# Keys and values of three cross-attentions, made inside the stages ahead of them

### What does this kernel compute?

```python
def xattn(x, context, Wq, Wk, Wv, Wo, bo):        # 16, 8, 16 and 8 heads in the four blocks
    q, k, v = x @ Wq, context @ Wk, context @ Wv  # by heads
    attn = softmax(einsum('bhid,bhjd->bhij', q, k) * scale)
    return einsum('bhij,bhjd->bhid', attn, v) @ Wo + bo
x = x + xattn0(layernorm(x), ctx); x = x + moe8(layernorm(x))
x = x + xattn1(layernorm(x), ctx); x = x + time_mixing(layernorm(x))
x = x + xattn2(layernorm(x), ctx); x = x + moe64(layernorm(x))
x = x + xattn3(layernorm(x), ctx); x = x + local_transformer(layernorm(x))
```

### Which lines change?

The setup becomes two helpers, `setup_pe` and `setup_act`, that do one product and one eviction. The first cross-attention keeps its setup. The second's 8 products go into the routing of the first mixture, ahead of the transposes back of blocks 0, 2 and 3; the third's 16 into the time mixing, four for each block; the fourth's 8 into the tail of the third cross-attention, where the last block's routing is all that is left (kind `z`). The order of products, the evictions and the number of both stay; the banks become 1 and 2, 4 and 5, 0 and 1.

```diff
-            XS.append([("li", "at", f), ("s", 0, 0), ("ml", "from", 2), ("mi", "from", 0), ("ls", "at", f), ("o", -3, 0),
+            XS.append([("li", "at", f), ("s", 0, 0), ("ml", "from", 2), ("mi", "from", 0), ("z", "from", 0),
+                       ("z", "from", 1), ("z", "from", 2), ("z", "from", 3), ("ls", "at", f), ("o", -3, 0),
...
+                    if kind == "z":
+                        if i == 2 and follow[i].get(turn - k) == NB - 1:
+                            yield kind, 0, 2 * k
+                            yield kind, 0, 2 * k + 1
+                        continue
...
+        setup_bank = [0, 1, 4, 0]
+
+        def setup_pe(pe, i, k):
+
+            c, n, nch, bank = XA[i], XA[i]["n"], chunks[i], ps[setup_bank[i] + k % 2]
+            b, part = divmod(k - nch, max(1, nch // 4))
+            if k == 0:
+                pe.wait_ge(d[n], LOADS[n])
+            if k < 2:
+                pe.wait_ge(s["xr_ev"], SLACK + sum(a[0] < i for a in xring))
+            pe.wait_ge(s["su_ev"], SLACK + SB[i] + k - 1)
+            if k < nch:
+                pe.matmul(bank[:, 0:NB * KV], wx[n + "Wk"][:, k * 128:(k + 1) * 128], ctxT[:, :],
+                          start=True, stop=True).then_inc(s["su_mm"], 1)
+            else:
+                w = min(512, c["h"] * c["dh"])
+                mm = pe.matmul(bank[0:KV, 0:w], ctxT[:, b * KV:(b + 1) * KV],
+                               wx[n + "Wv"][:, part * 512:part * 512 + w], start=True, stop=i > 0)
+                if i == 0:
+                    mm = pe.matmul(bank[0:KV, 0:w], ones[0:1, 0:KV], wx["L0bv"], start=False, stop=True)
+                mm.then_inc(s["su_mm"], 1)
+
+        def setup_act(act, i, k):
...
+            act.wait_ge(s["su_mm"], SLACK + SB[i] + k + 1)
...
+            elif k < nch:
+                for hh in range(2):
+                    lo = hh * dh
+                    dst = kbd_[n][lo:lo + dh, :, (2 * k + hh) * KV:(2 * k + hh + 1) * KV]
+                    ii = act.activation(dst, bank[lo:lo + dh, 0:NB * KV].rearrange("p (b j) -> p b j", b=NB), ACT.Copy)
+                ii.then_inc(s["su_ev"], 1)
+            else:
+                w = min(512, c["h"] * dh)
+                act.activation(vctx[:, b, part * 512:part * 512 + w], bank[0:KV, 0:w], ACT.Copy)\
+                   .then_inc(s["su_ev"], 1)
...
             pe.wait_ge(s["blk"], SLACK + NB * stage)
-            pe.wait_ge(d[n], LOADS[n])
-            for k, b, part in xsetup(i):
...
+            if clamp:
+                for k in range(setup[0]):
+                    setup_pe(pe, 0, k)
             pe.wait_ge(s["su_ev"], SLACK + SB[i] + setup[i])
...
+                elif kind == "z":
+                    setup_pe(pe, 3, k)
...
+                elif kind == "z":
+                    setup_act(act, 3, k)
...
+        route0_setup = [(0, 1, 2, 3), (), (4, 5), (6, 7)]
+
         def route0_pe(pe, stage):
...
             for b in range(NB):
+                for k in route0_setup[b]:
+                    setup_pe(pe, 1, k)
                 ln_pe_back(pe, NB * stage + b, 4 + b)
...
         def route0_act(act, stage):
             for b in range(NB):
+                for k in route0_setup[b]:
+                    setup_act(act, 1, k)
                 act.wait_ge(s["ln_back"], SLACK + NB * stage + b + 1)
...
             pe.wait_ge(s["blk"], SLACK + NB * stage)
+            pe.wait_ge(s["su_ev"], SLACK + (SB[2] if m == 0 else SB[3] + setup[3]))
             for j in range(NB):
                 pe.matmul(ps[j][:, :], zerob[:, 0:128], zerob[:, :], start=True, stop=False)
...
                 pe.matmul(ps[1][:, :], rw["k"][:, :], gsil[:, 1, :], start=True, stop=True).then_inc(s["rk_mm"], 1)
+                for k in (4 * b, 4 * b + 1):
+                    setup_pe(pe, 2, k)
                 if more:
                     pe.wait_ge(s["xn"], SLACK + B + 1)
                     ln_pe_in(pe, B + 1, x[:, block_of(b + 1)], 7)
                 pe.wait_ge(s["ksq"], SLACK + b + 1)
                 pe.wait_ge(s["rv"], SLACK + b)
                 pe.matmul(ps[2][:, :], rw["v"][:, :], hid[:, 2, :], start=True, stop=True).then_inc(s["v_mm"], 1)
+                for k in (4 * b + 2, 4 * b + 3):
+                    setup_pe(pe, 2, k)
                 if more:
                     ln_pe_back(pe, B + 1, 7)
...
                 act.activation(hid[:, 1, :], ps[1][:, :], ACT.Relu).then_inc(s["rk"], 1)
+                for k in range(4 * b, 4 * b + 4):
+                    setup_act(act, 2, k)
                 if more:
                     ln_act(act, NB * stage + b + 1, s["mixed"], 4 * b + 4)
```

More of the change, by code:

```diff
@@ L325, in xwide @@
             return xscores(n).rearrange("p a (g j) -> p a g j", g=4)
[L327 to L331, removed]
+        setup_bank = [0, 1, 4, 0]
[18 more added lines that the diff above has]
+        def setup_act(act, i, k):
+            c, n, nch, bank = XA[i], XA[i]["n"], chunks[i], ps[setup_bank[i] + k % 2]
+            dh = c["dh"]
+            b, part = divmod(k - nch, max(1, nch // 4))
+            act.wait_ge(s["su_mm"], SLACK + SB[i] + k + 1)
+            if k < nch and i == 0:
+                act.activation(kt0[:, :], bank[:, 0:NB * KV], ACT.Identity, bias=wx["L0bk"]).then_inc(s["su_ev"], 1)
+            elif k < nch:
[8 more added lines that the diff above has]
+                   .then_inc(s["su_ev"], 1)
         def xattn_pe(pe, i, stage):
@@ L455, in xattn_act @@
             act.preload_act_table_set("exp_and_others")
[L456 to L471, removed]
+            if clamp:
+                for k in range(setup[0]):
+                    setup_act(act, 0, k)
             if clamp:
```

### What does the profiler show before the change?

The page is one execution under the profiler, slowest core; times in us unless marked ns, Lnnn a source line. Parts: engine busy times, 40 slices in busy tenths (PEclk is TensorE's granted clock), DMA queues, the critical chain, the costliest instruction groups (busy, mean ns, idle before and its releaser), DMA issues. The chain is left out here.

```text
span 3287.7 us, 86965 instructions
## 1 busy us (share of the span) xinstructions
PE 3019.7 (92%) x35892; PEld 1698.5 (52%) x35892; DVE 2016.4 (61%) x3837; ACT 1569.9 (48%) x2839; POOL 1476.2 (45%) x1249
## 2 busy tenths in 40 slices
PE   6879987799999999889999999999999999999996
PEld 3444444355444444445555555555555555555554
DVE  6742235366222222467877777787778777777783
ACT  3512234355222222445666665666666566565663
POOL 5724421122444444335555445455555545445451
PEclk9989988699999999899999999999999999999998
DMA  2023300000544444001121111111211211111111
GB/s 81 1 82 123 123 8 1 1 9 17 149 122 122 122 122 106 4 23 35 29 53 35 41 28 47 48 28 36 52 41 28 50 38 35 34 48 45 30 28 34
DMA packets 66103, 169.11 MB, mean 51 GB/s; under 512 B 14386, under 2 KB 34003, under 8 KB 56883
## 3 DMA queue, kind: packets, MB, share of 16 engines
q1 hardware_dynamic: 65714, 163.56, 19.5%
HBM read 110.49 MB, written 2.69 MB: 34 GB/s over the span
## 5 line engine op out<-in xcount | busy, mean ns | idle before, releaser
L1294 POOL TENSOR_TENSOR arena<-arena 128x512 f32<-128x512 f32 x384 | 487.6, 1270 | 764.4 <-DVE arena L1237 764.4
L1182 ACT ACTIVATE arena<-ps 128x512 f32<-128x512 f32 x960 | 561.2, 595 | 317.7 <-PE ps L1022 150.7
L814 POOL TENSOR_TENSOR arena<-arena 128x512 f32<-128x512 f32 x280 | 353.9, 1264 | 408.6 <-PE ps L772 275.9
L797 DVE TENSOR_TENSOR arena<-ps,arena 128x512 f32<-128x512 f32 x280 | 193.8, 692 | 537.1 <-PE ps L766 532.5
L1015 PE MATMUL ps<-arena 128*128 128x512 f32 x768 | 409.9, 616 | 31.0 <-issue 29.9
L787 ACT ACTIVATE arena<-ps 128x512 f32<-128x512 f32 x280 | 167.2, 597 | 553.3 <-PE ps L764 553.3
L1298 POOL TENSOR_TENSOR arena<-arena,rs 128x512 f32<-128x512 f32 x384 | 400.3, 1043 | 59.3 <-DVE rs L1221 59.3
L1208 DVE TENSOR_REDUCE n<-arena 128x8 f32<-128x512 f32 x384 | 256.1, 667 | 178.3 <-ACT arena L1154 178.2
L1154 ACT ACTIVATE arena<-ps 128x512 f32<-128x512 f32 x384 | 228.8, 596 | 224.8 <-PE ps L1015 224.2
L772 PE MATMUL ps<-arena 128*128 128x512 f32 x560 | 286.9, 594 | 4.5 <-POOL arena L814 4.5
L764 PE MATMUL ps<-arena 128*128 128x512 f32 x560 | 287.5, 595 | 0.0
(11 more groups left out here) (195 smaller groups left out, 4699.6 us busy)
## 6 DMA issues: line engine op xcount, KB each, us to landing
arena<-arena SPq DMA_DIRECT2D x384, 128.0 KB, 2.5
arena<-cw_M SPq DMA_DIRECT2D x35, 768.0 KB, 5.8
arena<-cw_M SPq DMA_DIRECT2D x34, 512.0 KB, 6.0
arena<-cw_M SPq DMA_DIRECT2D x14, 1024.0 KB, 5.3
arena<-cw_M SPq DMA_DIRECT2D x43, 256.0 KB, 4.9
arena<-in_Wqkv SPq DMA_DIRECT2D x36, 256.0 KB, 3.1
arena<-in_M2gu SPq DMA_DIRECT2D x48, 128.0 KB, 2.0
arena<-in_M2dn SPq DMA_DIRECT2D x48, 64.0 KB, 2.0
```

Of the source, the lines that this page charges most:

```text
L814: pool.tensor_tensor(hid[:, st % 3, :], gup[:, st % 2, :], cwb[m][r][:, j * BT:(j + 1) * BT], ALU.mult).then_inc(s["hid"], 1)
L1182: act.activation(dst, src, ACT.Copy).then_inc(s["ring_ev"], 1)
L1294: pool.tensor_tensor(u, u, ww[:, k, :], ALU.add).then_inc(s["ad"], 1)
```

### How long did it take before?

| what | value |
| --- | --- |
| time, median of 3 runs | 3288.2 us (3286.59 to 3291.44) |
| the profiled execution's own time | 3289.36 us |
| its span in the trace | 3287.7 us |
| mean granted TensorE clock (1 is full) | 0.964 |
| busy share: TensorE, VectorE, ScalarE, GpSimd | 92%, 61%, 48%, 45% |

### What was predicted before the run?

Openings where VectorE and GpSimd wait, and the mixing's one chain through all engines, were taken as the path: 3288.2 - 44.6 + 4.5 + 18 + 3 = 3269 us. With 2 us for clock: 3267, 8 in 10 between 3255 and 3277.

### Did it help?

The kernel now needs 1.2% less time.

| | before | after |
| --- | --- | --- |
| time, median | 3287.9 us (4 runs) | 3247.24 us (4 runs, 3244.74 to 3254.40) |
| ratio, 95% interval | | 0.9878 (0.9863 to 0.9894) |
| the profiled execution's own time | 3289.36 us | 3254.40 us |
| its span | 3287.7 us | 3252.8 us |
| mean granted TensorE clock | 0.964 | 0.973 |

The account below looks back on a forecast made before the run.

Parts of the forecast that it names:

- What is removed: Three openings making keys and values, 12.31, 20.53 and 11.74 us, leave the path whole: 44.6 us saved.
- The price of the moved work: Products moved into routings and mixing, at the low clock, give back 25.5 us; 2 us off for the high clock.
- Time mixing: Four blocks of 13.26 us at clock 0.50 lengthen by about 3.5, 3.5, 6 and 5 us, 18 in all.
- both pairs of a block push its chain: In the mixing, one pair ahead of the next block's transposes and one ahead of those back delay it: 18 us.
- First routing: Key products fit TensorE's wait; value pairs of 3.2 us exceed waits of 1.70 and 0.16, gate products 4.5 us later.
- Last routing: Keys fit ScalarE's 8.13 us of waiting, but two value evictions stand ahead of the exponential: 3 us.
- The way to a slower time: Moved pairs cost their chains twice, TensorE issue and ScalarE eviction: 25.5 us become 51, time 3295 us; slower 0.03.

### Why was the prediction wrong?

The main cause of the 40.7 us: the three openings in which TensorE and ScalarE made keys and values while VectorE and GpSimd waited, 12.31, 20.53 and 11.74 us, left the path whole, and the 32 products cost only 8.6 us in the stages that took them in (the routing of the first mixture, the time mixing and the last block's routing of the second mixture), where TensorE was granted a higher clock with them than without. With the mixing's move alone the kernel saved 19.8 us, with the other two alone 23.1 us.

- **What is removed: right.** The prediction took 44.6 us off the path. In the trace after, the layer norm's transposes of the second and fourth cross-attention start after the same wait of 2.58 us as the first key product did before, and nothing of the openings is left.
- **The price of the moved work: the step that failed.** It was priced at the low clock throughout, with 2 us off for a higher one, though the products were to fill waits of TensorE in stages at that clock. 25.5 us were given back in the sum; 8.6 us were measured. In the stages that took the work in, the granted clock rose from 0.59 to 0.73 (first routing), from 0.60 to 0.76 (mixing) and from 0.64 to 0.78 (last routing).
- **The size of each term.** Time mixing: 18 us forecast, 7.45 measured in the profiled execution, 4.0 where it was the only move. That both pairs of a block push its chain was right; that each block took 13.26 us at 0.50 was not quite, as the first ran at 0.63 and the last took 7.53 us at 0.73. The two blocks with keys grew by 2.6 and 2.8 us (3.5 forecast); the third, with values at a clock of 0.86, by 1.15 us (6 forecast), its pairs of value products at about 2 us each where 3.2 had been reckoned; the last by 0.9 us (5 forecast). First routing: 4.5 us longer forecast, 0.93 shorter measured; the gate products did start 2.26 us late, but ran in 3.64 us where they took 6.83. Last routing: 3 us forecast, 2.11 measured (1.74 without the mixing's move), by the mechanism that was named: the exponential waits behind two value evictions.
- **That the clock is the cause is shown, not only read.** When the same products were added to the kernel before as matmuls that nobody reads, the first routing took 27.80 us in place of 29.51 and the mixing 59.92 in place of 56.35, and the whole kernel was no slower (ratio 0.9990, 0.9980 to 0.9999). With only zeros multiplied in TensorE's waits of the mixing, that stage took 46.97 us in place of 56.35 at a clock of 0.96 in place of 0.60. Where no products were moved in, routing and mixing kept their 29.49 and 56.33 us and their 0.59 and 0.60. The Trainium skill, "TensorE: Matmul & The Clock Gate", section "What's actually happening", says that TensorE's half rate is the default state and that activity releases it; the traces of these two stages agree: a product of 512 columns, two MATMULs in the trace, takes 2.08 us in the mixing at the low clock (1.2 GHz) and 1.12 us when its waits are filled (2.4 GHz).
- **The way to a slower time, that each pair would cost its chain twice,** as matmul on TensorE and as eviction on ScalarE: it did not happen. The mixing took 59.92 us with the matmuls alone and 60.36 us with their evictions as well.
- **What stays open.** The profiled execution, 3254.40 us, was the longest of four between 3244.74 and 3254.40; its span is 34.9 us below that of before, and the six stages account for 36.0 us. The interval of the ratio spans 35 to 45 us. The other three executions had a mean granted clock of 0.975 to 0.976 where this one had 0.973, but no trace shows their stages, so 5 us of the 40.7 are not placed. Stages that the change leaves alone differ as well: the local transformer, from its first product to the start of the last addition, took 1819.9 us in the profiled execution with the mixing's move alone, 1827.0 in that of before and 1828.4 in that of after. How much of the 16.9 us between forecast and measured price is the clock, and how much a wrong guess of what falls into waits, is not measured: no run has the moved products at the low clock throughout. Nor is it shown what else the clock depends on. In the third cross-attention's opening of before TensorE was busy all the time by the profile and yet stood at the low clock for 15 us:

```profile
606.89:622.00 15.11, 15.11 (x23) 5.92 (x24) 0.00 (x0) 9.51 (x20) 0.00 (x0) 0.50 0.00 0
```

Behind a mixing filled with unread matmuls the same opening ran at the high clock from its start, 15.39 us at 1.00 in place of 20.53 at 0.61. Behind the mixing filled with zeros it began at 1.00 as well, but stood at 0.50 from 602.00 to 609.00 us, busy all that time, and took 18.68 us.

### What carries over to other kernels?

Work that is moved into a stage where TensorE waits and runs at the low clock is not to be priced at that stage's clock: look at the granted clock of the stretch first, and ask what the moved work does to it. Here the products cost a third of what had been forecast for them at the low clock, and in the first routing less than nothing, since their neighbours ran faster too. Setup that depends on nothing near it can be placed in such a stage, in small pieces between the steps of its chain. Its evictions still count where the same engine owes the chain something: in the last routing two of them held up the exponential, which started 2.12 us later. Other placings were not tried.

### What did the runs show of the hardware?

A kernel can take matmuls that nobody reads and be no slower: 24 more products (8 in the first routing, 16 in the time mixing) left the time at 3283.53 us against 3286.45. Products of zeros lifted the clock as well, from 0.60 to 0.96 in the mixing. A busy TensorE is not always one at the high clock: the 15.11 us of the opening above stood at 0.50 throughout. The same code at the same place is not always granted the same clock: the mixing with all its moved products took 63.80 us at 0.76 in one kernel and 60.36 us at 0.80 in another, which differ only outside of it.
